# Two-batch mixture-of-experts kernel: reordered beginning, no clearing products, batch 1's last product partly feature-major

**Profiler page.** One profiled execution on the slowest core, in us unless ns is written; L12 is line 12 of the kernel. 1 busy time (PEld: TensorE's weight loads), 2 busy tenths in 40 slices (PEclk: granted clock), 3 DMA queues, 4 the chain that ended last, 5 costly groups with the idle time before them and its releaser, 6 DMA issues.

```text
span 425.4 us, 6432 instructions
## 1 busy us (share of the span) xinstructions
PE 420.4 (99%) x1927; PEld 347.1 (82%) x1927; DVE 355.4 (84%) x637; ACT 288.8 (68%) x530; POOL 15.5 (4%) x28
## 2 busy tenths in 40 slices
PE   7999999999999999999999999999999999999997
PEld 4888888888888888888888788888888888888897
DVE  4987889898888989888888898888889886569996
ACT  5656586676877777676786978768677774666530
POOL 2910000000000000000100000000000000000000
PEclk9999999999999999999999999999999999999999
DMA  7621841202211120211211112621111000005495
GB/s 239 191 64 52 161 137 49 76 26 61 63 49 51 50 76 25 62 64 44 69 50 54 47 49 75 137 68 57 49 51 50 1 2 0 2 0 113 132 264 198
DMA packets 47617, 32.02 MB, mean 75 GB/s; under 512 B 20384, under 2 KB 45728, under 8 KB 47584
## 3 DMA queue, kind: packets, MB, share of 16 engines
q1 hardware_dynamic: 45200, 29.24, 24.4%
q10 hardware_dynamic: 1664, 1.45, 1.0%
q0 software_dynamic: 720, 0.93, 1.0%
HBM read 27.41 MB, written 4.20 MB: 74 GB/s over the span
## 4 chain that ended last, share of the span: by engine, by line
PE 97%; DMA 1%; SPq 0%; DVE 0%; issue 0%
PE turn L1263 64%; PE acc L1263 32%; DMA xo<-in_x_dram 1%; PE acc L1441 0%; SPq L343 0%; SPq L392 0%; PE turn L1470 0%; PE turn L1467 0%; PE turn L1471 0%; PE turn L1474 0%; DVE xo L1195 0%; PE acc L1357 0%; PE acc L1479 0%; PE acc L1365 0%; PE turn L1365 0%
## 5 line engine op out<-in xcount | busy, mean ns | idle before, releaser
L1263 PE MATMUL turn<-xT_hi,w_lo 128*128 128x512 f32 (+1 forms) x368 | 140.1, 381 | 0.0
L1263 PE MATMUL turn<-xT_hi,w_hi 128*128 128x512 f32 (+1 forms) x368 | 139.8, 380 | 0.0
L1263 PE MATMUL turn<-xT_lo,w_hi 128*128 128x512 f32 (+1 forms) x368 | 139.8, 380 | 0.0
L905 DVE TENSOR_TENSOR h_lo<-h,h_hi 128x512 fp32r<-128x512 f32 x96 | 66.9, 698 | 35.6 <-ACT h_hi L661 35.2
L1263 PEld LDWEIGHTS turn<-xT_hi,w_lo 128*128 128x128 f32 x368 | 69.2, 188 | 13.8 <-DVE kept L961 0.3
L1263 PEld LDWEIGHTS turn<-xT_hi,w_hi 128*128 128x128 f32 x368 | 69.2, 188 | 13.1
L1263 PEld LDWEIGHTS turn<-xT_lo,w_hi 128*128 128x128 f32 x368 | 69.2, 188 | 13.1
L1263 PE MATMUL acc<-h_hi,w_lo 128*128 128x512 f32 x192 | 75.0, 390 | 0.0
L1263 PE MATMUL acc<-h_hi,w_hi 128*128 128x512 f32 x192 | 74.7, 389 | 0.0
L1263 PE MATMUL acc<-h_lo,w_hi 128*128 128x512 f32 x192 | 74.7, 389 | 0.0
L661 ACT ACTIVATE h_hi<-h 128x512 fp32r<-128x512 f32 x96 | 60.4, 629 | 7.2 <-DVE h L895 7.2
(11 more groups left out here) (171 smaller groups left out, 451.7 us busy)
## 6 DMA issues: line engine op xcount, KB each, us to landing
w_raw<-n_L_cond_skill_gate_dram SPq DMA_DIRECT2D x16, 256.0 KB, 3.0
w_raw<-in_L_cond_skill_up_dram SPq DMA_DIRECT2D x16, 256.0 KB, 3.0
w_raw<-n_L_cond_skill_down_dram SPq DMA_DIRECT2D x16, 256.0 KB, 2.7
w_raw<-_L_cond_shared_down_dram SPq DMA_DIRECT2D x8, 256.0 KB, 2.9
w_raw<-_L_cond_shared_gate_dram SPq DMA_DIRECT2D x7, 256.0 KB, 3.4
w_raw<-in_L_cond_shared_up_dram SPq DMA_DIRECT2D x7, 256.0 KB, 3.0
xo<-in_x_dram SPq DMA_DIRECT2D x3, 512.0 KB, 5.4
f_raw<-in_x_dram SPq DMA_DIRECT2D x16, 64.0 KB, 2.4
```

The source lines that it names most:

```text
L905: ve.tensor_tensor(h_lo[:, m % RING, :], h32[:, m % 2, :], h_hi[:, m % RING, :].bitcast(fp32), ALU.subtract).then_inc(h_split, 1)
L1263: ins = pe.matmul(o, l, r, start=start and i == 0, stop=stop and i == len(passes) - 1, skip_group_check=True)
```

**Starting point.**

| quantity | value |
|---|---|
| median of three runs | 427.22 us (426.93 to 427.23) |
| the profiled execution's own time | 427.53 us |
| its span in the profile | 425.4 us |
| TensorE (PE) busy | 420.4 us, 99% |
| VectorE (DVE) busy | 355.4 us, 84% |
| ScalarE (ACT) busy | 288.8 us, 68% |
| share of PE in the chain that ended last | 97% |
| PE waits from 0 to 30 us | zeros 1.2, x tiles by DMA 0.6, x rounded by ACT 0.6 us |
| PE waits from 330 us to the end | none |
| eight two-column clearing products | 0.7 us busy, mean 169 ns |
| granted TensorE clock | 9 or more tenths of full speed in all 40 slices |

**Reference program.**

```python
# x: (2, 1024, 256); per batch: shared expert + 2 of 8 skill experts (top-2 of softmax(cond_8)), I = 1024
out = 0
for g, u, d, we in experts:                      # shared expert has we = 1
    out += we * (gelu_tanh(x @ g) * (x @ u)) @ d
# second network; its expert is chosen from the last token of `out`
last = out[:, -1, :]
sel = argmax(softmax(gelu(last @ Wp1 + bp1) @ Wp2 + bp2))
h = gelu(out @ W1[sel] + b1[sel])                # F = 512
y = (h @ W2[sel] + b2[sel]) @ Wo + bo
result = x + out + 0.3 * y
```

**Patch.** The transposes of x's first half (`turn_x(0)`) move behind the first gate and up product, whose passes are reordered. The loads are issued in another order, x's tiles ahead of the rest; the softmax over cond_8, with two table loads, moves from the start into the third tile. The clearing products go; the first product into `acc` starts the sum itself. The split of Wo moves from GpSimd to ScalarE and VectorE, among the pairs. For batch 1, fold and the last product of the second half (t = 1, now feature-major) come ahead of the inner blocks of the first half; its rows are turned back, stored, loaded and added behind those blocks. For five inner blocks ScalarE evaluates Gelu twice, once rounded, in place of VectorE's cast.

```diff
+        row_bank = (acc[:, 0, 0, 0:H], acc[:, 0, 1, 0:H], turn[:, 0, 0:H], turn[:, 2, 0:H])
+        def rounded_twice(b, u, f):
+            return b == 1 and (u, f) < (1, 1)
...
-            for i in (0, 2):
-                load_x_tile(sp, i)
+            load_x_tile(sp, 0)
             load_first("u", shared_up, 0, first_loaded["u"])
-            load_x(0, 0)
             load_first("g", shared_gate, 1, w_loaded[0][0])
             load_first("u", shared_up, 1, w_loaded[0][1])
+            load_x(sp, 0, 0)
...
+            load_x(sp, 1, 1)
+            load_x(sp, 1, 0)
+            sp.wait_ge(routed, B)
...
+            store_rows(1, 0)
+            load_rows(1, 0)
             store_rows(1, 1)
-            store_rows(1, 0)
             load_rows(1, 1)
-            load_rows(1, 0)
...
-            pool.wait_ge(wo_loaded, 16)
-            pool.tensor_copy(wo_hi[:, :, :], wo_raw[:, :, :]).then_inc(wo_step, 1)
-            pool.wait_ge(wo_step, 1)
-            pool.tensor_tensor(wo_lo[:, :, :], wo_raw[:, :, :], wo_hi[:, :, :].bitcast(fp32),
-                               ALU.subtract).then_inc(wo_split, 1)
...
+                if k == 11:
+                    sc.wait_ge(wo_loaded, 16)
+                    sc.activation(wo_hi[:, :, :], wo_raw[:, :, :], ACT.Copy).then_inc(wo_hi_done, 1)
...
+            for i in (1, 2, 3):
+                load_x_tile(sc, i)
             sc.dma_start(logit[:, :, :], cond_8.partition_broadcast(P)).then_inc(cond_loaded, 16)
-            for i in (1, 3):
-                load_x_tile(sc, i)
-            sc.wait_ge(route_neg, 1)
-            for b in range(B):
-                last = sc.activation(prob[:, b, :], logit[:, b, :], ACT.Exp, bias=neg[:, b:b + 1])
-            last.then_inc(route_exp, 1)
-            load_table(ACT.Gelu_apprx_tanh, 4)
+            sc.wait_ge(zeros_ready, 1)
+            sc.activation(table_seed[:, 4:5], zeros[:, 0:1], ACT.Gelu_apprx_tanh)
...
+                if n == SOFTMAX:
+                    sc.wait_ge(route_neg, 1)
+                    load_table(ACT.Exp, 8)
                 if n < 3:
                     hi(1, ("g", "u", "d")[n])
+                if n == SOFTMAX:
+                    for b in range(B):
+                        last = sc.activation(prob[:, b, :], logit[:, b, :], ACT.Exp, bias=neg[:, b:b + 1])
+                    last.then_inc(route_exp, 1)
...
+                if n == SOFTMAX:
+                    load_table(ACT.Gelu_apprx_tanh, 9)
...
+            def inner(b, u, f):
+                i = u * FT + f
+                sc.wait_ge(inner_done, 2 * FT * b + i + 1)
+                if rounded_twice(b, u, f):
+                    sc.activation(hf_hi(b, 1 - u)[:, f, :], turn[:, INNER_BANKS[f], :], ACT.Gelu, bias=b1_c[:, b, f:f + 1]
+                                  ).then_inc(inner_rounded, 1)
...
+            def add_y(b, t, m):
+                i = KH * (2 * b + 1 - t) + m
                 ve.wait_ge(sum_done, i + 1)
-                ve.wait_ge(c_biased, KH * (2 - t))
-                ve.scalar_tensor_tensor(c_apart(0, t).rearrange("p (a k n) -> p k a n", k=KH, n=QB)[:, m],
-                                        turn[:, i, :].rearrange("p (a n) -> p a n", n=QB), MIX,
-                                        c_all(0)[:, t, m, :].rearrange("p (a n) -> p a n", n=QB), ALU.mult, ALU.add
...
+            inner(1, 0, 0)
+            flip_c(1, 0)
+            inner(1, 0, 1)
+            fold_rest(1)
+            inner(1, 0, 2)
+            add_rows(0, 0, 0)
+            inner(1, 0, 3)
+            add_rows(0, 0, 1)
+            add_rows(0, 1, 0)
+            add_rows(0, 1, 1)
+            add_y(1, 1, 0)
+            add_y(1, 1, 1)
+            flip_c(1, 1)
+            for f in range(FT):
+                inner(1, 1, f)
+            add_rows(1, 1, 0)
+            add_rows(1, 1, 1)
+            add_rows(1, 0, 0)
+            add_rows(1, 0, 1)
+            ve.wait_ge(c_added, 2)
+            ve.wait_ge(sum_done, 7)
+            ve.scalar_tensor_tensor(xo[:, 1, 0:2, :], acc[:, 0, :, 0:H], MIX, xo[:, 1, 0:2, :], ALU.mult, ALU.add
+                                    ).then_inc(out_ready[1], 1)
+            for g in (2, 3):
+                ve.wait_ge(sum_done, 6 + g)
+                ve.scalar_tensor_tensor(xo[:, 1, g, :], row_bank[g], MIX, xo[:, 1, g, :], ALU.mult, ALU.add
+                                        ).then_inc(out_ready[1], 1)
...
-                        clear(t)
...
-                                 h_hi[:, r, :], h_lo[:, r, :])], False, j == STEPS - 1 and i == IT - 1)
+                                 h_hi[:, r, :], h_lo[:, r, :])], j == 0 and i == 0, j == STEPS - 1 and i == IT - 1)
...
+            def final_second_half():
+                pe.wait_ge(nav_gelu, 2)
+                pe.wait_ge(router_dve, 7)
+                for f2 in (0, 2):
+                    pe.wait_ge(fold_split, 2 + f2 // 2 + 1)
+                    for m in range(KH):
+                        for f in (f2, f2 + 1):
+                            pe.wait_ge(inner_split, 2 * FT + f + 1)
+                            cols = slice(m * P, (m + 1) * P)
+                            last = product(acc[:, 1, m, :],
+                                           [(fold_of(xT_hi, 1)[:, f, cols], fold_of(xT_lo, 1)[:, f, cols],
+                                             hf_hi(1, 1)[:, f, :], hf_lo(1, 1)[:, f, :])], f == 0, f == FT - 1)
+                        if f2:
+                            last.then_inc(sum_done, 1)
+            def final_first_half():
+                def rows(g, f):
+                    tok = slice(g * P, (g + 1) * P)
+                    return product(row_bank[g], [(hf_hi(1, 0)[:, f, tok], hf_lo(1, 0)[:, f, tok],
+                                                  fold_of(xT_hi, 1)[:, f, :], fold_of(xT_lo, 1)[:, f, :])],
+                                   f == 0, f == FT - 1)
+                for g in (0, 1):
+                    for f in range(FT - 1):
+                        pe.wait_ge(inner_split, 3 * FT + f + 1)
+                        rows(g, f)
+                pe.wait_ge(inner_split, 4 * FT)
+                for g in (0, 1):
+                    last = rows(g, FT - 1)
+                last.then_inc(sum_done, 1)
+                for g in (2, 3):
+                    pe.wait_ge(inner_gelu, 3 * FT + INNER_BANKS.index(2 * (g - 2)) + 1)
+                    for f in range(FT):
+                        last = rows(g, f)
+                    last.then_inc(sum_done, 1)
...
+                gate, up = (turn[:, bank, :] for bank in HEAD_BANKS[0])
+                (gh0, gl0, xh0, xl0), (gh1, gl1, xh1, xl1) = (w_term(0, G0 + k, 0, 2 + k) for k in range(KH))
+                (uh0, ul0, _, _), (uh1, ul1, _, _) = (w_term(0, PR3 + k, 0, 2 + k) for k in range(KH))
+                def add(o, w, xs, start=False, stop=False):
+                    return pe.matmul(o, w, xs, start=start, stop=stop, skip_group_check=True)
+                pe.wait_ge(first_split["g"], 1)
+                pe.wait_ge(x_hi_done, 1)
+                add(gate, gh0, xh0, start=True)
+                add(gate, gl0, xh0)
+                pe.wait_ge(first_hi_done["u"], 1)
+                add(up, uh0, xh0, start=True)
+                pe.wait_ge(x11_hi_done, 1)
+                add(gate, gh1, xh1)
+                add(gate, gl1, xh1)
+                add(up, uh1, xh1)
+                pe.wait_ge(x_split, 1)
+                add(gate, gh0, xl0)
+                add(up, uh0, xl0)
+                pe.wait_ge(x_split, KH)
+                add(gate, gh1, xl1, stop=True).then_inc(gate_done, 1)
+                add(up, uh1, xl1)
+                pe.wait_ge(first_split["u"], 1)
+                add(up, ul0, xh0)
+                add(up, ul1, xh1, stop=True).then_inc(up_done, 1)
+                turn_x(0)
...
-            idle_product(3)
+            idle_product(4)
...
-                    clear(1)
-                    clear(0)
...
-            for b in range(B):
-                if b:
-                    for f in range(FT):
-                        inner(b, 0, f)
-                    inner(b, 1, 0)
-                    inner(b, 1, 1)
-                fold(b)
-                inner(b, 1, 2)
-                inner(b, 1, 3)
-                for u in range(2):
-                    for m in range(2):
-                        if b:
-                            final(b, u, PIECES[2 * u + m])
-                        else:
-                            final_columns(u, m)
+            fold(0)
+            inner(0, 1, 2)
+            inner(0, 1, 3)
+            for u in range(2):
+                for m in range(2):
+                    final_columns(u, m)
+            inner(1, 0, 0)
+            inner(1, 0, 1)
+            fold(1)
+            inner(1, 0, 2)
+            inner(1, 0, 3)
+            final_second_half()
+            for f in range(FT):
+                inner(1, 1, f)
+            final_first_half()
```

(198 more changed lines are left out.)

139 lines of the change are left out of this document (28 added, 111 removed).

**After the run.** The edit hardly moved the run time (+0.17%).

The changed kernel takes 427.90 us, the median of 11 runs (426.83 to 428.72), where the kernel before on the same chip takes 427.22 us (426.84 to 427.76). The ratio is 1.0017 with a 95% interval of 1.0009 to 1.0024: 0.7 us slower, where 1.3 us faster was forecast.

The account below looks back on a forecast made before the run. TensorE, busy 99% of the span, was taken to bound the kernel; 0.7 + 0.4 + 0.3 - 0.1 = 1.3 us gained gave 425.9 us, range 425.0 to 427.1 us.

Parts of the forecast that it names:

- starts as before: Start of the run: the first pass still waits for the last x tile and its rounding, so its start is unchanged.
- The beginning: First pass to second tile: other passes fill about 0.75 us of TensorE idle time; 0.7 us gained.
- the gap inside the first tile: First pass to second tile, 4.36 us: 3.6 us counted as work, about 0.75 us as idle time.
- The clears: Eight two-column products of 169 ns on TensorE go; they overlap with neighbours, so half is counted, 0.4 us gained.
- The last product: Batch 1 on TensorE: 48 passes of 256 columns (5.76 us) become 24 of 512 (5.44 us); 0.3 us gained.
- Gelu on ScalarE: Early tiles: copies and softmax table loads delay Gelu about a microsecond, holding TensorE in third and fourth tile; 0.1 us lost.
- The trip of the rows: Batch 1's end: second half's rows are transposed only some 9 us ahead of TensorE's end, then stored, loaded and added.
- tail case: End of the run: rows take 3 us more beside other stores, giving back all gain, 427.9 us; no chance of its own.

**Why the prediction was wrong.**

**The main cause** is two costs that the sum put at nothing: x's last tile lands later, and the last stores crowd. Each is shown by putting one part of the change back.

The first part is the loads. Three of x's four tiles are loaded from ScalarE's queue and one from SyncE's, with a weight block issued right behind, in place of two from each, and the first product waits for the last tile. With these loads alone put back the changed kernel took 426.95 us against 427.46 before (ratio 0.9987, 0.9978 to 0.9995). The second part is batch 1's end, which issues its stores all in the last microseconds. With this end alone put back the changed kernel took 426.99 us against 427.46 (0.9989, 0.9979 to 0.9999). As it is, the changed kernel stands at 1.0017 (1.0009 to 1.0024) and, on another chip, at 1.0031 (1.0017 to 1.0045). These intervals do not touch the other two, so either part put back turns the sign and, by the ratios, brings back 1.2 us or more. With both put back it took 426.50 us against 427.32 (0.9981, 0.9972 to 0.9990).

In the profiled executions of the kernel before and the changed one, the first product starts 0.5 us later, and from the start of TensorE's last pass to the end of the span it is 1.1 us longer. The spread goes with the loads: the five series of executions with three tiles on one queue have 1.9 to 3.1 us between the shortest and the longest, those with two and two, the kernel before among them, 0.9 to 1.1 us.

**The first pass "starts as before".** This step failed. The prediction said that the first pass waits for x's last tile and its rounding, and took that tile's landing as given, though the change reorders just these loads. In five traces with three tiles on one queue the last tile took 4.5 to 5.2 us and the first product started at 7.4 to 8.1 us, in the kernel before at 7.17. The wait was also misread. In the kernel before, what held the rounding last was not the tile: the last transposes end at 6.28 us by their row, but ScalarE is still at the softmax's second table load, and it rounds only at 6.45 us.

```profile
4.98 1.30 PE L1441 MATMUL acc<-ident,xo 128*128 128x128 f32 x8 [0.19 <-DMA xo<-in_x_dram]
5.04 1.28 ACT L610 ACT_TABLE_LOAD   x1
...
6.45 0.58 ACT L708 ACTIVATE xT_hi<-acc 128x512 fp32r<-128x512 f32 x1
```

The change moves this table load away. With the old loads and the old end the transposes end at 6.30 us, ScalarE rounds at 6.22 and the first pass starts at 6.97 us: 0.2 us that the prediction did not count and that the new loads took away again.

**The beginning, 0.7 us.** The forecast for the gap inside the first tile was right: first pass to second tile was 4.36 us and is 3.6 us, in every kernel with the new beginning. Against these 0.7 us, 0.5 and 0.9 us were lost in front of the first pass in the two profiles of the changed kernel. With the old loads and the old end the second tile starts at 10.60 us instead of 11.53.

**The clears, 0.4 us.** About right. At the first clears the distance from their place to the next tile falls from 1.56 to 1.36 us; over all places of the clears TensorE's lead on the kernel before grows by 0.46 us.

**The last product, 0.3 us.** TensorE gained 0.16 us. The passes are as fast as forecast (24 of 512 columns in 5.45 us), but where the last inner block comes in, two passes start 0.18 and 0.22 us behind the pass ahead of each, not 0.12. They are the first that use this block's split; that they waited for it is likely but not shown.

**Gelu on ScalarE, 0.1 us lost.** It did not happen: the softmax's table loads lie at 17.6 and 21.1 us, and TensorE waits for nothing behind the first product.

**The trip of the rows.** This term was missing from the sum. The prediction named the path, the second half's rows going out to DRAM and back and the crowded stores behind them, but priced it only as a tail case, at 3 us more for the trip. The path was right and the size was not. From the last transpose to the addition of the rows it is 7.3 us in the changed kernel, 6.2 before. VectorE waits 0.3 to 1.1 us for the rows in the six traces with the new end. In four of them the last store is still issued 0.8 us after the start of the last pass, as before; in one of the two of the changed kernel it is 1.0 us, and with the first up-weight block issued 0.5 us later it is 1.5 us, so the trip has next to no time to spare.

The later landing is in every trace with the new end. Batch 1's stores from SyncE, spread over 6.8 us before, are issued in 2.2 us. The last store, issued at 422.81 us, ends the span 3.0 us later; with the old end it is 2.1 us. The four other profiles with the new end and all its stores show 2.85 to 3.0 us, the three with the old end 2.1. Put into the kernel before by itself, the end cost 0.4 us in the median (ratio 1.0004, 0.9995 to 1.0013), and with the old loads in place it cost about 0.3 us (0.9987 with it, 0.9981 without): small, and not clear of zero in the times. Without the two stores of the second half the changed kernel took 427.01 us (ratio 0.9991, 0.9978 to 1.0004) and its last landing 2.6 us, so in that one trace they are about 0.35 of the 0.9 us. The 0.3 us forecast on TensorE for this part had no chance against a landing of 0.9 us more.

**What stays open.** New loads and new end together cost more than each by itself: with the old loads and the old end the kernel is at 0.9981, with either one new at 0.9987 and 0.9989, with both at 1.0017 and 1.0031. That is 0.9 to 1.5 us more than the two added, and only a part of it is seen, in the rows that came back late in two of the four traces with both. The longest executions, up to 430.2 us, were not profiled. Five long ones (428.6 us and more) show a mean granted TensorE clock of 0.996, all other executions of the new kernels 0.998 or more, but others nearly as long, 428.85 and 429.77 us, show 1.000 and 0.999, so the clock alone does not explain them. Nor is it shown why three tiles on one queue land late. With the first up-weight block issued 0.5 us later the tile landed no earlier (4.75 us), which speaks for the queue. The Trainium skill says in "DMA: Bandwidth & Descriptors", section "Queues, rings and completion order", that each engine for transfers takes turns between the queue rows that it has work for. By that rule ScalarE's row would get only its turns as long as SyncE's is never empty, and a third tile in it would come late; the late landings agree, but no run here separates the rule from other reasons.

**What to carry to other kernels.**

When the first product waits for a load, its landing is a term of the sum of its own: a change to the order or the queue of the loads must be priced before anything that it makes possible behind it, and be judged over several executions, since the spread (1 us against 2 to 3) tells as much as one trace. Where TensorE is 99% busy, look at what lies behind its last pass: work that ends TensorE 0.2 us earlier but collects the stores in the last two microseconds brought nothing here, and cost 0.3 to 0.4 us in the median. Undo such parts one at a time and also together: either one put back hid what the other cost, and what was left of the change without both was worth 0.8 us.

**What the runs showed of the hardware.**

The last store of 128 KB landed 1.7 us after its issue where the transfer engines had just fallen idle, and 2.4 to 2.5 us after it with 896 KB of stores issued in the 2 us ahead; with 384 KB of them left, issued in the last 0.7 us, it was 2.3 us. The kernel before issues 896 KB of stores ahead of its last one too, but from 3.4 us ahead of it on. So in these traces how much is stored counts less than whether it has drained when the last store comes.

A tile of 128 KB issued at 1.7 to 1.8 us landed at 6.3 to 7.0 us as the third on its queue. With two tiles on each queue the last transposes start, by the ends of their rows, at about 5.9 us in three profiles and at 6.4 us in one. The Trainium skill says in "DMA: Bandwidth & Descriptors", section "Issuing engines are not separate DMA queues", that issuing from several engines at once saves only the sequencer's time. The runs here agree that sequencer time is not what counts, as the last tile is issued at 1.7 to 1.8 us either way; but where it stood in its queue did go with its landing, and there the measurement decides. What was loaded ahead of it and beside it changed as well, and no run here separates that from the queue.
